# Late loads issued by ScalarE instead of SyncE, and the experts' weighted sum as four SCALAR_TENSOR_TENSORs, in an eight-core macaron block on Trainium2

## The chip, the cores and the metric

The kernel runs on the 8 cores of one Trainium2 chip, two cores for each of the four sequences of the batch. Nothing is exchanged between cores. The metric is the device time of the slowest core, in microseconds (us).

## The reference, cut to what matters

```python
x = x + 0.5 * ffn(layernorm(x))      # layer 0: causal attention, then four experts
x = x + attn(layernorm(x))           # layer 1: attention over all keys, ALiBi, no experts
x = x + 0.5 * ffn(layernorm(x))      # layer 2: the same weights as layer 0

def ffn(x):
    q, k = rms(heads(wq)), rms(heads(wk)); v = heads(wv)          # on h = rms(x), 16 heads of 8
    x = x + (softmax(causal(q @ k.T) * 8**-0.5) @ v) @ wo.T       # features 0..31 keep x
    xf = rms(x)
    wts = top-2 of softmax(xf @ gate_w.T), renormalised, zero elsewhere      # 4 experts
    moe = wts[0]*o0 + wts[1]*o1 + wts[2]*o2 + wts[3]*o3           # features 0..31 set to 0
    return x + moe
```

`x` is 4 x 1024 x 128, float32. `o0` to `o3` are four small feed-forward experts; each is computed for every token and weighted afterwards.

## The kernel before, in words

A core holds one sequence of 1024 tokens as 8 tiles of 128 (for layer 2 it needs only the outputs of its own 4 tiles). A layer goes through its tiles in chunks. The work is cut into named steps `(kind, layer, chunk, ...)`:

- Preparation of a chunk, the steps `p_...`: `p_stats` and `p_norm` (VectorE, GpSimd), `p_turn` (TensorE transposes, ScalarE copies), `p_qk` and `p_v` (projections), in layers 0 and 2 `p_sum`, `p_root`, `p_spread` (the norm of q and k by heads), then `p_split`, in which ScalarE (L1083) and GpSimd (L1467) cut q and k into three bf16 parts. `p_store` (SyncE, L1511) writes the parts to a scratch in HBM in six DMAs, and `stack` (SyncE, L1529) reads them back as the stacks `KS` and `QS`, in which a head's operands lie across 64 partitions.
- Attention of a unit of queries and a group of four heads: `max` (matmul L855, with mask matmuls L858 in layers 0 and 2, and a VectorE reduction L1146), `split` and `turn` (the maxima are turned and written into `QS` by DMA), `score` (matmul L878, exponential on ScalarE L1029), `values` (float32 matmul L899, four instructions of 32 columns each for a tile of keys), `evac` and `out`.
- The end of a chunk, the steps `m_...`: `m_aturn`, `m_ao`, the norm, the gate and routing, the experts `m_gelu` and `m_silu` (matmul L1000), `m_down` for each tile of tokens (matmul L1010 into one PSUM bank, 4 x 96 columns, then VectorE L1356, L1360, L1361), and `m_x`, which adds the result to `X` (L1369).

Six PSUM banks form a ring that all matmul steps share; a bank is free again when its last reader has signalled.

The order of the steps on each engine is not written out by hand. `all_steps()` lists every step with its engine, an assumed duration and what it waits for; `plan()` plays this list in time and, whenever an engine is free, takes the ready step with the greatest `way`: the longest path from the step to the end of the kernel plus a constant by kind (`URGENCY`) and by layer (`PREP_URGENCY`, `DONE_URGENCY`). `RELUCTANCE` is taken off on ScalarE for a step that needs another activation table, `SWITCH_RELUCTANCE` on TensorE for a step that goes from `values` to another kind or back. `LANDING` holds the assumed time from a load's issue to its data. The engines then run their lists in order, with semaphore waits between them.

All loads are issued by SyncE at the start: x in four parts, the early weights, two small tensors, the mask rows of layers 0 and 2 (`keys00`, `rows00`, `keys01`, `rows01`), then five that are needed later: `w_late` (2050 KB, the weights of the experts, the output projections and layer 1) and the mask rows of layer 1 (`keys10`, `rows10`, `keys11`, `rows11`, 256 KB each, 16 partitions). What `m_down` does on VectorE before the change:

```python
dve.tensor_tensor(WD[:, t % 2, :, :], <bank as p e n>, <RT[:, 9, t, :] over n>, ALU.mult).then_inc(sm["v_work"], 1)
dve_waits.wait_ge("v_work", sm, nth["v", s])
link(dve.tensor_reduce(WS[:, t % 2, :], <WD as p n e>, AXX, ALU.add))
link(dve.tensor_tensor(UM[:, t, KEEP0:D], UM[:, t, KEEP0:D], WS[:, t % 2, :], ALU.add))
```

`RT[:, 9, t, e]` is a token's weight for expert e. `link` lets the engine's next instruction wait for this one's end. The bank is given back at the end of the first of the three.

## Time and profile before

| what | value |
|---|---|
| median of 3 runs | 616.17 us (614.53 to 618.31) |
| the profiled execution, its time | 618.75 us |
| its span (slowest core, core 4) | 617.0 us |
| spans of the eight cores | 607.4 to 617.0 us |
| TensorE busy | 562.1 us, 91% |
| VectorE busy | 433.0 us, 70% |
| ScalarE busy | 410.1 us, 66% |
| GpSimd busy | 146.9 us, 24% |

The span runs from the first to the last instruction of a core. The profile comes from one execution, whose time stands beside its span; the other runs were not profiled. PE is TensorE, DVE VectorE, ACT ScalarE, POOL GpSimd and SP SyncE. The granted clock of TensorE is given as a share of 2.4 GHz; 0.50 is 1.2 GHz. Lines such as L855 are lines of the kernel before.

### The profile page before, as it was taken

Reading aid. Unit: us, or ns where it says so; the run is one execution under the profiler, and the core shown is the slowest. Engines: PE = TensorE matmul, PEld = TensorE weight load, DVE = VectorE, ACT = ScalarE, POOL = GpSimd, SP = SyncE. Lnnn points to the kernel's source line nnn. Section 1 sums busy time; section 2 is a strip of 40 time slices with the busy share of each in tenths; the row PEclk is TensorE's granted clock in tenths of the full one; section 3 lists DMA queues with packets and bytes.
Section 4 is the critical chain, followed back from the end, with each engine's and each line's share of the span. In section 5 each row is a group of like instructions: output and inputs, shape, how many; then the busy total and the mean of one; then the engine's idle time right before and its main releaser. Section 6 shows DMA issues by size and latency. Waiting matters only on the chain.

```text
span 617.0 us, 12718 instructions; the slowest of 8 cores (607.4 to 617.0 us)
## 1 busy us (share of the span) xinstructions
PE 562.1 (91%) x4854; PEld 282.9 (46%) x4854; DVE 433.0 (70%) x1080; ACT 410.1 (66%) x766; POOL 146.9 (24%) x407
## 2 busy tenths in 40 slices
PE   3629999999999999999978999999999999999976
PEld 2417445657544544354312232244334545656755
DVE  4317697685999486886569899987796657296433
ACT  2213657857675877688864677679878978838633
POOL 7223342141413022110301011032203224411110
PEclk9555599989999997999988899999999999999998
DMA  8953220012120002100210000001220110300000
GB/s 128 215 131 105 77 78 2 1 36 70 38 71 3 1 2 57 49 2 1 67 38 2 2 2 2 2 3 33 81 62 4 41 40 3 80 2 2 12 5 5
DMA packets 26077, 23.99 MB, mean 39 GB/s; under 512 B 5728, under 2 KB 23424, under 8 KB 25728
## 3 DMA queue, kind: packets, MB, share of 16 engines
q1 hardware_dynamic: 26016, 23.18, 14.9%
q8 instruction: 38, 0.62, 0.4%
q14 instruction: 23, 0.19, 0.1%
HBM read 13.84 MB, written 8.91 MB: 37 GB/s over the span
## 4 chain that ended last, share of the span: by engine, by line
PE 66%; DVE 18%; DMA 6%; ACT 4%; POOL 2%; issue 2%; SPq 2%; POOLq 0%; DVEq 0%; ACTq 0%
PE PS L878 16%; PE PS L899 16%; DVE NM L1146 13%; PE PS L855 9%; PE PS L1000 9%; PE PS L835 4%; PE PS L858 3%; PE PS L1010 3%; DMA QS<-scratch_parts 3%; DMA scratch_parts<-PARTS 2%; ACT EXPS L1029 2%; PE PS L922 2%; PE PS L868 1%; PE PS L942 1%; DVE WS L1360 1%
## 5 line engine op out<-in xcount | busy, mean ns | idle before, releaser
L1146 DVE TENSOR_REDUCE NM<-PS 128x1 f32<-128x512 f32 (+1 forms) x544 | 314.3, 632 | 78.5 <-PE PS L855 42.8
L1029 ACT ACTIVATE EXPS<-PS 128x512 f32<-128x512 f32 x496 | 279.2, 599 | 95.9 <-PE PS L878 91.7
L878 PE MATMUL PS<-QS,KS 64*128 64x256 bf16 (+2 forms) x992 | 193.1, 280 | 7.7 <-DVE NM L1146 3.7
L855 PE MATMUL PS<-KS,QS 64*128 64x512 bf16 (+1 forms) x544 | 160.6, 382 | 18.4 <-DMA QS<-scratch_parts 15.6
L899 PE MATMUL PS<-EXPS,V 128*32 128x256 f32 (+2 forms) x1984 | 159.5, 398 | 1.8 <-ACT EXPS L1029 1.7
L878 PEld LDWEIGHTS PS<-QS,KS 64*128 64x128 bf16 x992 | 62.5, 94 | 147.8 <-issue 56.1
L855 PEld LDWEIGHTS PS<-KS,QS 64*128 64x128 bf16 x544 | 44.1, 97 | 45.2 <-issue 20.7
L899 PEld LDWEIGHTS PS<-EXPS,V 128*32 128x32 f32 x1984 | 40.9, 109 | 48.9 <-issue 35.4
L1000 PE MATMUL PS<-HID,W 128*128 128x256 f32 (+1 forms) x266 | 61.5, 374 | 0.8 <-ACT HID L1114 0.8
L1429 POOL CAST CT<-NM 128x8 bf16<-128x8 f32 (+2 forms) x44 | 8.5, 192 | 198.5 <-DVE NM L1157 98.9
L1415 POOL TENSOR_SCALAR_AFFINE_SELECT EXPS<-EXPS 128x512 f32<-128x512 f32 x48 | 30.7, 641 | 102.9 <-ACT EXPS L1029 96.5
L858 PE MATMUL PS<-negrows,rowsel 64*128 64x128 bf16 x384 | 50.3, 237 | 0.0
L1000 PEld LDWEIGHTS PS<-HID,W 128*128 128x128 f32 x266 | 44.8, 199 | 11.2 <-issue 4.7
L858 PEld LDWEIGHTS PS<-negrows,rowsel 64*128 64x128 bf16 x384 | 36.5, 105 | 12.1 <-issue 1.7
L1037 ACT ACTIVATE OT<-PS 128x256 f32<-128x256 f32 (+2 forms) x44 | 17.8, 407 | 27.3 <-PE PS L899 27.1
L1467 POOL TENSOR_TENSOR SQ<-QK,PARTS 128x256 f32<-128x256 f32 (+1 forms) x24 | 15.0, 630 | 52.3 <-ACT PARTS L1083 52.2
L1114 ACT ACTIVATE HID<-PS 128x512 f32<-128x512 f32 (+2 forms) x42 | 19.3, 505 | 11.8 <-PE PS L1000 11.5
L1029 ACT ACT_TABLE_LOAD x19 | 24.4, 1283 | 0.3
L1010 PE MATMUL PS<-W,HID 128*128 128x96 f32 x192 | 23.3, 278 | 0.5 <-ACT HID L1114 0.5
L1010 PEld LDWEIGHTS PS<-W,HID 128*128 128x128 f32 x192 | 22.0, 192 | 2.2 <-issue 1.3
L1173 DVE COPY CTS<-PS 24x256 bf16<-24x256 bf16 (+3 forms) x44 | 12.6, 286 | 14.2 <-PE PS L868 13.5
L835 PE MATMUL PS<-ident,OT 128*128 128x128 f32 x96 | 19.8, 299 | 1.2 <-ACT OT L1037 0.7
(116 smaller groups left out, 456.0 us busy)
## 6 DMA issues: line engine op xcount, KB each, us to landing
KS<-scratch_parts SPq DMA_DIRECT2D x24, 192.0 KB
scratch_parts<-PARTS SPq DMA_DIRECT2D x20, 192.0 KB, 2.1
QS<-scratch_parts SPq DMA_DIRECT2D x16, 192.0 KB
scratch_parts<-PARTS SPq DMA_DIRECT2D x20, 128.0 KB, 2.0
W<-weights SPq DMA_DIRECT2D x1, 2050.0 KB, 17.4
scratch_parts<-PARTS SPq DMA_DIRECT2D x24, 64.0 KB, 1.7
KS<-key_rows SPq DMA_DIRECT2D x4, 256.0 KB, 14.9
QS<-query_rows SPq DMA_DIRECT2D x4, 256.0 KB, 16.1
```

The lines of the kernel that those rows point to most:

```text
L835: last = pe.transpose(to[:, t * P:(t + 1) * P], source(t), ident[:, :])
L855: last = pe.matmul(to[:, 0:hi - lo], head_of_stack(QS, g, l, j, a, 1), head_of_stack(KS, g, l, j, lo // P, (hi - lo) // P), start=True, st ...
L858: last = pe.matmul(to[:, at - lo:at - lo + P], rowsel[rows_of(g), k, :], negrows[rows_of(g), k, :], start=False, stop=(k == 1))
L878: last = pe.matmul(to[:, k * n * P:(k + 1) * n * P], head_of_stack(KS, g, l, j + k, kt, 1), head_of_stack(QS, g, l, j + k, lo, n), start=T ...
L899: last = pe.matmul(to[32 * j:32 * j + 32, (lo - a0) * P:na * P], V[:, l % 2, kt, VW * h:VW * h + 32], exps(l, u, g, kt)[:, j, :], start=(k ...
L1000: last = pe.matmul(to[:, k * n:(k + 1) * n], wcol(name, at, at + P), rows, start=(i == 0), stop=(i == len(src) - 1))
L1010: last = pe.matmul(to[:, e * OUTW:(e + 1) * OUTW], hidden[:, k, t * P:(t + 1) * P], wcol(f"d{e}", k * D + KEEP0, (k + 1) * D), start=(k == ...
L1029: act.activation(exps(l, u, g, kt)[:, j:j + many, :], ring_bank(s, many * n).rearrange("p (j n) -> p j n", j=many), ACT.Exp).then_inc(sm[" ...
L1037: act.activation(OT[:, i % 2, 0:UNITS[l][u][1] * P], sums_bank(l, u, g), ACT.Copy).then_inc(sm["s_evac"], 1)
L1114: act.activation(m.RAW[name][:, :, 0:n], raw, ACT.Gelu).then_inc(sm["s_gelu"], 1)
L1146: dve.tensor_reduce(NM[:, i % 2, (lo - k0 * P) // BANK, a - a0, j:j + 1], ring_bank(s, hi - lo), AXX, ALU.max, negate=True).then_inc(sm["v ...
L1415: pool.affine_select(out=square, in_=square, compare_op=ALU.is_ge, fill=0.0, base=0, pattern=[[0, 4], [1, P]], channel_multiplier=-1).then ...
```

## The change: who issues five loads, how the weighted sum is formed, and the planner's constants

The last five loads leave SyncE's list and become steps of ScalarE, with an assumed 0.1 us each on ScalarE. Each may be issued only when `rows01`, the last of the early loads, has landed. The products `WD` and sums `WS` go; four SCALAR_TENSOR_TENSORs, each waiting for the one before, read the experts' columns from PSUM and add them to `UM` with the token's weight. `m_x` gets an explicit wait for the last of them. All 42 `URGENCY` constants, the layers' constants, both reluctances and some landing times are other numbers.

```diff
-    "keys00", "rows00", "keys01", "rows01", "w_late", "keys10", "rows10", "keys11", "rows11"]
+    "keys00", "rows00", "keys01", "rows01"]
+LATE_LOADS = ["w_late", "keys10", "rows10", "keys11", "rows11"]
 URGENCY (some of the 42)
-  'load': 41.4, 'max': -1.2, 'score': 33.4, 'values': -10.7, 'p_root': -171.5, 'p_split': -212.8, 'w_late': -91.7
+  'load': -175.4, 'max': -8.3, 'score': 24.0, 'values': 6.1, 'p_root': -320.5, 'p_split': -225.3, 'w_late': 27.7
-RELUCTANCE = 36.0
-PREP_URGENCY = [130.6, 95.8, 9.0]
-DONE_URGENCY = [48.1, -51.3, -2.4]
-SWITCH_RELUCTANCE = 8.3
+RELUCTANCE = 71.6
+PREP_URGENCY = [144.1, 102.8, 27.2]
+DONE_URGENCY = [76.6, 45.8, 71.9]
+SWITCH_RELUCTANCE = 22.1
 LANDING
-  w_late 18.0, keys10 20.0, rows10 21.0, keys11 22.0, rows11 23.0
+  w_late 16.0, keys10 20.0, rows10 20.0, keys11 20.0, rows11 20.0
+    for name in LATE_LOADS:
+        step(("load", name), ("s", 0.1, [("d", ("load", LOADS[-1]))]))
...
+                    if s[0] == "load":
+                        act_waits.wait_ge("d_rows01", sm, 16)
+                        to, source = load_of(s[1])
+                        act.dma_start(to, source).then_inc(sm["d_" + s[1]], 16)
...
-                        dve.tensor_tensor(WD[:, t % 2, :, :], ring_bank(s, E * OUTW).rearrange("p (e n) -> p e n", e=E),
-                                          RT[:, 9, t, :].unsqueeze(2).to_broadcast([P, E, OUTW]), ALU.mult)\
-                            .then_inc(sm["v_work"], 1)
-                        dve_waits.wait_ge("v_work", sm, nth["v", s])
-                        link(dve.tensor_reduce(WS[:, t % 2, :], WD[:, t % 2, :, :].rearrange("p e n -> p n e"), AXX, ALU.add))
-                        link(dve.tensor_tensor(UM[:, t, KEEP0:D], UM[:, t, KEEP0:D], WS[:, t % 2, :], ALU.add))
+                        down, kept = ring_bank(s, E * OUTW), UM[:, t, KEEP0:D]
+                        for e in range(E):
+                            last = dve.scalar_tensor_tensor(kept, down[:, e * OUTW:(e + 1) * OUTW], RT[:, 9, t, e:e + 1], kept,
+                                                            ALU.mult, ALU.add)
+                            if e < E - 1:
+                                link(last)
+                        last.then_inc(sm["v_work"], 1)
                     elif s[0] == "m_x":
...
+                        dve_waits.wait_ge("v_work", sm, latest("v", downs(l, c)))
```

## Rows read from the trace of the kernel before

**Rows 1.** The page: TensorE's busy time, share of the span and instructions.

```profile
PE 562.1 (91%) x4854; PEld 282.9 (46%) x4854; DVE 433.0 (70%) x1080; ACT 410.1 (66%) x766; POOL 146.9 (24%) x407
```

**Rows 2.** Busy time of each engine, clock, DMA share and GB/s by stretch, core 4.

```profile
34.00:43.00 9.00, 0.00 (x0) 0.00 (x0) 0.00 (x0) 2.38 (x7) 3.69 (x6) 0.50 0.56 162
43.00:74.00 31.00, 30.86 (x207) 19.99 (x208) 20.72 (x50) 12.86 (x22) 9.40 (x26) 0.50 0.27 82
74.00:300.00 226.00, 221.47 (x1830) 115.69 (x1826) 175.48 (x438) 163.80 (x297) 57.71 (x145) 0.98 0.11 31
```

**Rows 3.** The chain that ended last, in order of time: start, us, what.

```profile
22.64 11.82 DMA scratch_parts<-PARTS
...
43.14 0.40 PE PS L855 x2
```

**Rows 4.** SyncE's timeline: start, us, the DMAs that it issues.

```profile
6.14 0.42 SPq L1501 DMA_DIRECT2D W<-weights  x1
...
8.36 0.43 SPq L1501 DMA_DIRECT2D QS<-query_rows  x1
19.07 4.08 SPq L1511 DMA_DIRECT2D scratch_parts<-PARTS  x6
34.48 0.83 SPq L1529 DMA_DIRECT2D KS<-scratch_parts  x1
```

**Rows 5.** DMAs issued between 5.7 and 6.5 us: KB each, us to landing.

```profile
W<-weights SPq DMA_DIRECT2D x1, 2050.0 KB, 17.4
...
QS<-query_rows SPq DMA_DIRECT2D x1, 256.0 KB, 11.6
```

**Rows 6.** The last late load, issued at 8.36 us.

```profile
QS<-query_rows SPq DMA_DIRECT2D x1, 256.0 KB, 23.3
```

**Rows 7.** Stores issued between 22 and 23 us.

```profile
scratch_parts<-PARTS SPq DMA_DIRECT2D x2, 64.0 KB, 12.1
```

**Rows 8.** The page: stores of this size in the whole run.

```profile
scratch_parts<-PARTS SPq DMA_DIRECT2D x24, 64.0 KB, 1.7
```

**Rows 9.** ScalarE's timeline around the first stores.

```profile
14.65 1.28 ACT L1067 ACT_TABLE_LOAD   x1
16.62 0.63 ACT L1067 ACTIVATE SQ<-ROOT 128x512 f32<-128x512 f32 x1 [0.68 <-DVE ROOT L1238]
...
34.55 0.72 ACT L1083 ACTIVATE PARTS<-QK 128x256 bf16<-128x256 f32 x2 [8.21 <-DMA scratch_parts<-PARTS]
```

**Rows 10.** The chain at the end of the kernel.

```profile
612.95 0.57 DVE WD L1356
...
614.66 0.29 DVE X L1369
```

**Rows 11.** VectorE by line and form: count, busy us, mean ns, idle before.

```profile
L1244 DVE SCALAR_TENSOR_TENSOR QK<-QK,VEC,PS 128x128 f32<-128x128 f32 x4 | 1.4, 342 | 0.4 <-PE PS L835 0.4
...
L1278 DVE TENSOR_TENSOR UM<-UM,PS 128x96 f32<-128x96 f32 x2 | 0.5, 254 | 1.3 <-PE PS L969 1.3
```

**Rows 12.** The page: the chain's shares of the span by line.

```profile
PE PS L878 16%; PE PS L899 16%; DVE NM L1146 13%; PE PS L855 9%; PE PS L1000 9%; PE PS L835 4%; PE PS L858 3%; PE PS L1010 3%; DMA QS<-scratch_parts 3%; DMA scratch_parts<-PARTS 2%; ACT EXPS L1029 2%; PE PS L922 2%; PE PS L868 1%; PE PS L942 1%; DVE WS L1360 1%
```

**Rows 13.** TensorE's timeline: groups of `values` matmuls and what follows them.

```profile
206.05 0.64 PE L899 MATMUL PS<-EXPS,V 128*32 128x256 f32 x8
206.62 0.39 PE L878 MATMUL PS<-QS,KS 64*128 64x256 bf16 x2
...
212.28 1.07 PE L899 MATMUL PS<-EXPS,V 128*32 128x256 f32 x16
213.28 0.39 PE L878 MATMUL PS<-QS,KS 64*128 64x256 bf16 x2
```

**Rows 14.** TensorE by line: the `values` matmuls of the run.

```profile
L899 PE MATMUL PS<-EXPS,V 128*32 128x256 f32 (+2 forms) x1984 | 159.5, 398 | 1.8 <-ACT EXPS L1029 1.7
```

**Rows 15.** Core 3, the same columns as Rows 2.

```profile
43.00:51.00 8.00, 7.93 (x61) 6.53 (x61) 5.60 (x16) 1.01 (x2) 0.49 (x3) 0.50 0.30 90
51.00:74.00 23.00, 21.91 (x223) 12.08 (x221) 21.38 (x52) 16.75 (x31) 13.97 (x38) 1.00 0.39 113
```

More of the change, by code:

```diff
@@ new lines @@
+    "keys00", "rows00", "keys01", "rows01"]
+LATE_LOADS = ["w_late", "keys10", "rows10", "keys11", "rows11"]
+URGENCY = {'diag': -269.1,
+           'draw': -36.7,
+           'evac': -288.6,
+           'load': -175.4,
+           'm_ao': 101.3,
+           'm_aturn': 178.1,
+           'm_down': 38.7,
+           'm_gate': -0.9,
+           'm_gelu': 22.5,
+           'm_logits': 59.1,
+           'm_norm': 120.6,
+           'm_out': -11.4,
+           'm_rexp': 356.5,
+           'm_rms': 151.6,
+           'm_route': -188.8,
+           'm_silu': 2.5,
+           'm_square': -80.5,
+           'm_u': 59.3,
+           'm_x': 47.9,
+           'm_yturn': 194.3,
+           'max': -8.3,
+           'ones': 175.3,
+           'out': 28.8,
+           'p_norm': 119.9,
+           'p_qk': 424.1,
+           'p_root': -320.5,
+           'p_split': -225.3,
+           'p_spread': 5.8,
+           'p_square': -41.1,
+           'p_stats': 36.7,
+           'p_store': 201.5,
+           'p_sum': -24.1,
+           'p_turn': -9.8,
+           'p_v': -3.3,
+           'rescale': -198.6,
+           'score': 24.0,
+           'split': 54.0,
+           'stack': -244.6,
+           'turn': 8.8,
+           'values': 6.1,
+           'w_early': -160.3,
+           'w_late': 27.7}
@@ L387, in all_steps @@
             ps = {("d", ("stack", l, c)) for c in chunks_over(l, (position(l, a), 1)) + chunks_over(l, (lo // P, n // P))}
-            ps = sorted(ps) + [("d", ("load", f"{k}{l % 2}{e}")) for e in range(2) for k in ("keys", "rows")]
+            ps = sorted(ps) + [("s" if l % 2 else "d", ("load", f"{k}{l % 2}{e}")) for e in range(2) for k in ("keys", "rows")]
             if part == 1:
@@ L762, in macaron_kernel @@
             sm[n] = sem(n)
-        for name in LOADS:
+        for name in LOADS + LATE_LOADS:
             sm["d_" + name] = sem("d_" + name)
```

81 lines of the change are left out of this document (21 added, 60 removed).

## The prediction, made before the changed kernel was run

> **What bounds the kernel now.** I read the shares of busy time first: TensorE is busy for 562.1 of 617.0 us, so no other engine can be the bound over the whole run [rows 1]. Then the stretches of core 4: up to 43 us TensorE mostly waits (nothing at all from 34 to 43 us), from 43 to 74 us it is busy for 30.9 of 31 us, and from 74 to 300 us for 221.5 of 226 us [rows 2]. So the kernel has a start in which something other than TensorE sets the time, and behind it a long part in which a microsecond is worth a microsecond of TensorE. What comes in earlier at 43 us comes out earlier at the end, as long as TensorE stays as full.
>
> What sets the start is in the chain: the last store of the first chunk's parts takes 11.82 us to land, and the first `max` matmul starts at 43.14 us [rows 3]. SyncE issues the stores from 19.07 to 23.1 us and can issue the first read of a stack only at 34.48 us, when they have landed [rows 4]. Why do they take so long? `rows01`, issued just ahead of the 6.14 us of `w_late`, lands 11.6 us later, about 17.3 us; `w_late` 17.4 us after its issue, at 23.5 us [rows 4, 5]; the last late load, issued at 8.36 us, 23.3 us later, at 31.7 us [rows 4, 6]. Two stores issued at about 22 us land 12.1 us later, at about 34.3 us [rows 7]; the same kind of store takes 1.7 us over the run [rows 8]. They land just behind the last load: the trace reads as one queue, served in order.
>
> **Part 1: the loads leave the queue ahead of the stores.** Removed from SyncE: five issues, 0.42 us each in the first and last rows [rows 4]; worth nothing there, as SyncE then has nothing to do until 19.07 us. The gain is in the 10.4 us (12.1 less 1.7) that the stores wait.
>
> The upper bound of the gain: nothing ahead of the stores and nothing beside them. The last one, issued at 22.64 us [rows 3], lands at 24.3 us, ten us earlier, and the first `max` too: 10.1 us.
>
> Two things eat into it. First, ScalarE must wait for `rows01` at 17.3 us, then issue five DMAs. At SyncE's 0.42 us that is 2.1 us, until 19.4 us (the planner assumes 0.5 us for all five). Queued behind it on ScalarE is `p_root`, which started at 16.62 us, with its table load of 1.28 us that was hidden at 14.65 us [rows 9]; behind `p_root` wait TensorE's transposes of `p_spread`, `p_split`, GpSimd's half of the splits and SyncE's stores. By the assumed durations, `p_root` becomes ready at about the time at which `rows01` is assumed to be in (both near 13.6 us), so either order is possible. If the loads come first, the stores come up to 4.1 us later (19.4 + 1.3 against 16.6); if they come behind the splits, they come no later. POOL's list is not passed.
>
> Second, the bytes have to be moved all the same. The late loads need 14.4 us of the DMA engines (17.3 to 31.7 us), the stores 2.8 us (31.7 to 34.5 us), the reads of the stack up to 5.0 us (share 0.56 of 34 to 43 us [rows 2]). The trace shows one queue only, never two side by side, so I bound it. With even shares and loads ahead of `p_root`: last store issued at 26.7, landed at 26.7 + 1.7 + 2.8 = 31.2 us, the stack up to 2.7 us slower by the loads that are left, the first `max` at 31.2 + 8.7 + 2.7 = 42.6 us, a gain of 0.5. With the loads behind the splits: 22.64 + 1.7 + 2.8 = 27.1, plus 8.7 and at most 5.0, 40.8 us, a gain of 2.3. If the loads are served first in either queue: they begin 2.1 us later than now and `p_root` waits too, so the start is up to 3.6 us later than now. So between -10.1 and +3.6. I take -3.5 us: near the even shares, somewhat towards the free bound, since each mask load touches 16 partitions only and moves slowly (four of 256 KB from 23.5 to 31.7 us, 2 us each), and a store need not wait for the same place.
>
> In the Trainium skill, DMA: Bandwidth & Descriptors, section Queues, rings and completion order, says that SyncE and ScalarE own a ring each on the same DMA engines and that an engine goes round its rings packet by packet; the order of landings above agrees with one ring served in order, and no run here has two.
>
> `w_late` lands later than at 23.5 us. The VectorE step that scales it waits in VectorE's list with `p_sum` and `p_spread` of the second chunk behind it. It must be late by several us before that counts, as the second chunk's splits waited for the stores anyway (8.21 us [rows 9]); I set it to nothing. If that cover is gone, it costs what the landing lags behind the planner's 16 us.
>
> **Part 2: four additions from PSUM.** A tile costs 1.71 us now (612.95 to 614.66 us) [rows 10]. A SCALAR_TENSOR_TENSOR of 128x96 from PSUM isn't in the trace. The nearest rows are the TENSOR_TENSOR of 128x96 from PSUM at 254 ns and the SCALAR_TENSOR_TENSOR of 128x128 from PSUM at 342 ns [rows 11]. With 0.03 us between two dependent ones, four cost 1.14 to 1.49 us; I take 0.28 each, 1.24 us, since the columns are those of the first. It saves 0.47 us a tile (0.22 to 0.57). There are 12 tiles. The old sum has 1% of the chain, about 6.2 us at 0.82 each, some 7 tiles [rows 12]; in the middle TensorE is full beside it, at the end it is not. I count half of them: 3.5 x 0.47 = 1.6 us (bounds: 0.2, the last tile alone, and 6.8, all twelve). The bank is held for 1.24 instead of 0.57 us, which the other five of the ring hide; 0.67 us a tile if they are full. The wait of `m_x` costs nothing: the last addition stands ahead of it on the same engine.
>
> **Part 3: another order.** All priorities change, so all lists do. What can be priced is the grouping of `values`. A group of 16 matmuls takes 1.00 us until the next kind starts (212.28 to 213.28), one of 8 takes 0.57 [rows 13]; eight more cost 0.43, so that entering the kind costs 0.14 us. Eights are the common size; 1984 such matmuls [rows 14] make about 248 groups and 35 us. Leaving `values` for a score is now encouraged by 35.8 (44.1 of urgency less 8.3), then discouraged by 4.2; entering it is discouraged by 52.4, then by 40.0. The first makes groups longer, the second lets them start with fewer ready. I take 18 groups fewer, -2.5 us. The bounds are -17 us (half as many groups) and +17 us (half of the eights fall apart into fours, 124 groups more).
>
> **The sum**, against the profiled execution: 618.75 - 3.5 - 1.6 - 2.5 = 611.15 us. That execution is 2.6 us above the median of the runs shown (616.17), so 608.6 us.
>
> **The rivals.** (a) *The start gains nothing.* ScalarE's wait and the loads beside the stores take back what the queue gave. For it: the 14.4 us of loads fall into the same 25 us in any case, and ScalarE's list is short of slack there. Against it: stores need only 2.8 us of the engines and now wait 10.4. Time: 618.75 - 1.6 - 2.5 - 2.6 = 612.1 us. The Trainium skill, DMA: Bandwidth & Descriptors, section Issuing engines are not separate DMA queues, speaks for this rival: DMAs from several engines interleave on the same DMA engines, and spreading them saves only the issue time; by that rule the start stays where it is.
>
> (b) *The clock comes back early.* The granted clock is 0.50, 1.2 GHz, from 43 to 74 us on core 4 [rows 2]; on core 3, with the same work, it rose to 1.00, 2.4 GHz, at 51 us [rows 15], and core 3's span is 607.4 against 617.0 us. If TensorE is fed sooner and all eight cores rise so, the slowest core gains up to 9.6 us on top: 599.0 us. Against it: on core 4 the engine was full for 31 us before the rise, so being busy did not bring it quickly, and the slowest of eight counts.
>
> (c) *Slower: `values` falls apart.* The lower bar to enter it makes TensorE take each tile of keys as soon as its exponentials are there. 124 more groups at 0.14 are +17.4 us; with 5.1 us gained by the other two parts 628.5 us. It decides from 5.1 / 0.14 = 36 more groups on. Against it: the stay bonus has grown too, and VectorE, at 20.7 of 31 us, has room early [rows 2].
>
> (d) *The loads don't move in effect*: ScalarE reaches them so late or so early that the stores see the same queue of bytes and `w_late` stalls VectorE: about 614 us.
>
> **How the numbers follow.** My forecast has 0.42 (own range 603 to 615), (a) 0.25, (b) 0.12, (c) 0.16, (d) 0.05. The range of 598 to 622 takes in the bounds of parts 1 and 2 and half of those of part 3; left out are most of (c) and a little below (b), under 2 in 10. A change of 1% (610.0 and 622.3 us) is about what a measurement of this kernel can tell from none. Faster by more: two thirds of the forecast, (b), and a quarter of (a), 0.47; slower by more: most of (c) and a little of the rest, 0.16; within, 0.37.
>
> **What would show it.** Part 1: the stores' time to landing in the first 30 us (12 us now; 3 to 6 by me), SyncE's first stack read at about 30 us, the first `max` near 39.6 us, `p_root` up to 4 us later; `w_late` landing after 25 us. If the first `max` is at 43 us, (a). Part 2: twelve times four SCALAR_TENSOR_TENSORs of 128x96 at 0.25 to 0.34 us, 1.15 to 1.5 us a tile. Part 3: fewer than 248 groups of `values`; more than 284 mean (c). I would be wrong outright if TensorE's busy time changed by more than 10 us, or if idle time appeared behind 43 us, in the hand-over between layers above all, where a changed order of the preparations can open a gap that no row of before prices.

## The result, and the profile after

The changed kernel takes 622.24 us (median of 6 runs, 621.82 to 626.34); the kernel before, run beside it, 617.19 us (6 runs, 614.53 to 620.09). The ratio is 1.0072, with a 95% interval of 1.0042 to 1.0102: 0.4 to 1.0% slower, where 1.2% faster was forecast. At 622.24 us it lies just outside the stated range of 598 to 622 us. Medians below are of all executions of a kernel; an execution in which one half of the chip ran slow at a lower clock is left out of the ratios, so that a median and its ratio need not match to the last tenth. All lines below are lines of the changed kernel unless another is named (score L896, `max` L873, `values` L917, stores L1525, first stack read L1543).

The page first; it answers to [rows 1]. TensorE has the same 4854 instructions and is busy 5 us longer, VectorE 2.5 us less. Below it are the page's two DMA queues, which were one before; 3.15 MB in 272 packets is ScalarE's.

```profile
PE 567.1 (91%) x4854; PEld 290.4 (47%) x4854; DVE 430.5 (69%) x1092; ACT 417.6 (67%) x772; POOL 145.6 (23%) x407
...
q1 hardware_dynamic: 25744, 20.03, 12.5%
q10 hardware_dynamic: 272, 3.15, 2.4%
```

ScalarE's timeline on the slowest core (3) answers to [rows 9]. The five issues begin when `rows01` has landed; the fourth of them takes 0.64 us here, and 1.33 to 1.74 us on cores 1, 2, 4 and 7. The table load stands behind them, exposed, and `p_root` starts at 20.89 us instead of 16.62.

```profile
15.24 0.38 ACT L1037 ACTIVATE V<-PS 128x256 f32<-128x256 f32 x1 [1.31 <-PE PS L948]
17.09 0.40 ACTq L1043 DMA_DIRECT2D W<-weights  x1
...
18.45 0.64 ACTq L1043 DMA_DIRECT2D KS<-key_rows  x1
19.12 0.44 ACTq L1043 DMA_DIRECT2D QS<-query_rows  x1
19.59 1.28 ACT L1089 ACT_TABLE_LOAD   x1 [3.96 <-issue]
20.89 0.63 ACT L1089 ACTIVATE SQ<-ROOT 128x512 f32<-128x512 f32 x1
```

SyncE's timeline on the same core answers to [rows 4]. The stores are issued 4.2 us later than before, and the first stack read comes 3.8 us later (38.30 against 34.48). So the stores still take 10 to 11 us to land.

```profile
23.32 4.78 SPq L1525 DMA_DIRECT2D scratch_parts<-PARTS  x6
38.30 0.83 SPq L1543 DMA_DIRECT2D KS<-scratch_parts  x1
```

The times to landing, answering to [rows 5 to 7], for DMAs issued at 17.1, 19.1 and 26.5 to 28.2 us:

```profile
W<-weights ACTq DMA_DIRECT2D x1, 2050.0 KB, 12.2
...
QS<-query_rows ACTq DMA_DIRECT2D x1, 256.0 KB, 17.2
...
scratch_parts<-PARTS SPq DMA_DIRECT2D x2, 64.0 KB, 10.6
```

The last late load lands at 19.1 + 17.2 = 36.3 us, the last store at 38.3: still just behind the loads, though on another queue. What the queues moved from 23 to 31 us, and then from 31 to 33 us (packets, MB, share; q1 is SyncE's with the stores, q10 ScalarE's with the loads):

```profile
q10 hardware_dynamic: 130, 1.25, 106.2%
...
q10 hardware_dynamic: 25, 0.15, 59.9%
q1 hardware_dynamic: 181, 0.09, 28.0%
```

The stores were issued from 23.32 us on, and until 31.3 us not one of their packets moved. On core 3 the first `max` starts at 47.12 us, 4.0 us later than the 43.14 of [rows 3]; over the eight cores it is 45.2 to 48.95 us, against 41.7 to 43.65.

From there on the cores part. The list of cores (span, mean clock), shortened:

```profile
core 0: 602.7 us, clock 0.943
...
core 3: 619.8 us, clock 0.989
...
core 6: 613.9 us, clock 0.925
core 7: 605.9 us, clock 0.958
```

Six of eight cores end at 602.2 to 608.7 us, where the eight of before ended at 607.4 to 617.0, although they start 3 to 5 us later. Core 3 and core 6 do not. The recorded clock is of no use on core 3 (0.989 over a span in which its matmuls are slow), so I read the matmuls' own durations: the scores of one form, issued from 80 to 105 us, first on core 3, then on core 0 (min/median/max in ns).

```profile
L896 PE MATMUL PS<-QS,KS x26: 389/417/418, 79.8 to 104.1; 64*128 64x256 bf16 x26
```

```profile
L896 PE MATMUL PS<-QS,KS x34: 269/274/280, 84.5 to 105.0; 64*128 64x256 bf16 x34
```

The same matmul takes 417 ns on core 3 and 274 on core 0: 1.2 and 2.4 GHz. By these durations the slow level ends at 73.5 us on core 0 and at 111.9 us on core 3, 38 us later; core 3's span is 17.1 us longer. TensorE is busy for all of 74 to 112 us on both cores.

The end of the chain answers to [rows 10], VectorE's line to [rows 11]: four additions and `m_x` behind them, from 616.03 to 617.44 us, 1.41 us where the old sum took 1.71; one addition is 318 ns.

```profile
616.03 0.33 DVE UM L1380
...
617.44 0.29 DVE X L1393
```

```profile
L1380 DVE SCALAR_TENSOR_TENSOR UM<-PS,RT,UM 128x96 f32<-128x96 f32 x48 | 15.3, 318 | 14.6 <-PE PS L1028 13.3
```

So three things were to be explained: the start that came later and not earlier, the late rise of the clock on some cores, and a net loss with a tail that became shorter. The three parts of the change can be run apart. "Ratio" below is always to the kernel before on the same chip, with its 95% interval.

### The profile page after: what moved, and what is told of

Its sections match the earlier page's. It is cut to its first block, busy times and chain, and to the rows that moved or that the text cites. A ratio compares the mean times of both kernels' runs of the same rounds, so it can differ in the third digit from the quotient of the medians.

```text
span 619.8 us, 12762 instructions; the slowest of 8 cores (602.2 to 619.8 us)
## 1 busy us (share of the span) xinstructions
PE 567.1 (91%) x4854; PEld 290.4 (47%) x4854; DVE 430.5 (69%) x1092; ACT 417.6 (67%) x772; POOL 145.6 (23%) x407
## 3 DMA queue, kind: packets, MB, share of 16 engines
q10 hardware_dynamic: 272, 3.15, 2.4%
## 4 chain that ended last, share of the span: by engine, by line
PE 73%; DVE 11%; DMA 7%; SPq 3%; ACT 3%; issue 2%; POOL 1%; ACTq 0%; POOLq 0%; DVEq 0%
PE PS L917 19%; PE PS L896 18%; PE PS L873 11%; DVE NM L1168 9%; PE PS L1018 8%; PE PS L853 5%; PE PS L1028 4%; DMA QS<-scratch_parts 3%; PE PS L876 3%; DMA scratch_parts<-PARTS 2%; DMA QS<-query_rows 2%; PE PS L940 2%; PE PS L886 1%; SPq L1543 1%; ACT EXPS L1051 1%
## 5 line engine op out<-in xcount | busy, mean ns | idle before, releaser
L896 PE MATMUL PS<-QS,KS 64*128 64x256 bf16 (+2 forms) x992 | 193.6, 282 | 5.9 <-DVE NM L1168 2.9
L873 PE MATMUL PS<-KS,QS 64*128 64x512 bf16 (+1 forms) x544 | 168.2, 388 | 15.8 <-DMA QS<-scratch_parts 14.9
L917 PE MATMUL PS<-EXPS,V 128*32 128x256 f32 (+2 forms) x1984 | 161.6, 403 | 1.4 <-ACT EXPS L1051 1.3
L896 PEld LDWEIGHTS PS<-QS,KS 64*128 64x128 bf16 x992 | 64.2, 95 | 141.1 <-issue 48.3
L873 PEld LDWEIGHTS PS<-KS,QS 64*128 64x128 bf16 x544 | 46.4, 98 | 39.5 <-issue 19.0
L917 PEld LDWEIGHTS PS<-EXPS,V 128*32 128x32 f32 x1984 | 40.7, 110 | 49.3 <-issue 38.0
L1018 PE MATMUL PS<-HID,W 128*128 128x256 f32 (+1 forms) x266 | 59.8, 373 | 1.9 <-ACT HID L1136 1.6
L876 PE MATMUL PS<-negrows,rowsel 64*128 64x128 bf16 x384 | 55.8, 247 | 0.0
L876 PEld LDWEIGHTS PS<-negrows,rowsel 64*128 64x128 bf16 x384 | 39.9, 109 | 15.9 <-issue 6.7
L1380 DVE SCALAR_TENSOR_TENSOR UM<-PS,RT,UM 128x96 f32<-128x96 f32 x48 | 15.3, 318 | 14.6 <-PE PS L1028 13.3
```

Source lines behind the costliest of these rows:

```text
L873: last = pe.matmul(to[:, 0:hi - lo], head_of_stack(QS, g, l, j, a, 1), head_of_stack(KS, g, l, j, lo // P, (hi - lo) // P), start=True, st ...
L876: last = pe.matmul(to[:, at - lo:at - lo + P], rowsel[rows_of(g), k, :], negrows[rows_of(g), k, :], start=False, stop=(k == 1))
L896: last = pe.matmul(to[:, k * n * P:(k + 1) * n * P], head_of_stack(KS, g, l, j + k, kt, 1), head_of_stack(QS, g, l, j + k, lo, n), start=T ...
L917: last = pe.matmul(to[32 * j:32 * j + 32, (lo - a0) * P:na * P], V[:, l % 2, kt, VW * h:VW * h + 32], exps(l, u, g, kt)[:, j, :], start=(k ...
L1018: last = pe.matmul(to[:, k * n:(k + 1) * n], wcol(name, at, at + P), rows, start=(i == 0), stop=(i == len(src) - 1))
```

## The experiments

### The parts apart

| loads | order | sum | ratio (interval) | kernel |
|---|---|---|---|---|
| SyncE | before | four additions | 0.9956 (0.993 to 0.9983) | e4 |
| SyncE | new | old | 0.9997 (0.996 to 1.0033) | e8 |
| SyncE | new | four additions | 0.9954 (0.992 to 0.9988) | e1 |
| ScalarE | before | old | 1.0071 (1.0038 to 1.0104) | e14 |
| ScalarE | new | old | 1.0109 (1.0062 to 1.0156) | e3 |
| ScalarE | new | four additions | 1.0072 (1.0042 to 1.0102) | the changed kernel |

**The loads back on SyncE (e1).** The changed kernel, but:

```diff
+        late = [("load", n) for n in LATE_LOADS]
+        order["s"] = [s for s in order["s"] if s not in late]
+        at = order["d"].index(("load", "rows01")) + 1
+        order["d"][at:at] = late
```

> The changed kernel with one thing undone: the five late loads are issued by SyncE right behind rows01, without a wait; all other lists as in the changed kernel. Theory A (the start of the changed kernel is late because ScalarE waits for rows01, issues five DMAs and loads its table with p_root behind them, and because the DMA engines serve the stores behind the loads whichever queue issued them): the first max of the cores comes back from 45 to 49 us to 42 to 44 us, the stores still take 11 to 12 us, and every core ends about 4 us earlier. Theory B (the late rise of TensorE's clock on one or two cores is what makes the slowest core slow, and it has to do with the changed order or the late start): if it has to do with the start, the cores that end above 612 us go and the time is about 600 us; if with the order, the slowest core stays near 616 us.

Measured: 617.47 us, the stores issued from 18.91 us and landed 12.0 us later, first stack read 33.84 us, first `max` 42.5 to 45.0 us. The start is that of before again. Against the changed kernel it is 1.2% by the ratios. Theory B's part on the start is refuted: cores 0 and 6 still leave the slow level late, at 86.7 and 91.6 us, and end at 608.6 and 612.2 us.

**The order alone (e8).** The same with the old sum; only the planner's constants differ from the kernel before.

> The kernel before with the changed kernel's order alone: late loads on SyncE as before, the old weighted sum with its two buffers, the new constants and so the new lists. Theory A (the new order is worth something behind the start): cores whose clock rises by 77 us end at 604 to 608 us, against 607 to 617 us before. Rival: the order is worth nothing and the gain of those cores is that of the four additions: they end as before, 610 to 614 us.

Measured: 620.11 us, ratio 0.9997, and over all nothing: the interval holds 1, and it leaves no room for more than 0.4% either way. Core by core it is not nothing. A core of e1 (core 3, span 599.7 us) and one of e4 below (core 7, 609.5 us) have the same loads, sum and mean recorded clock (0.946) and differ in the order. From the first `max` to the end, TensorE's columns first:

```profile
42.96:599.70 556.74, 535.32 (x4798) 272.66 (x4798) 417.80 (x1051) 406.23 (x747) 126.07 (x358) 0.96 0.11 30
```

```profile
42.83:609.50 566.67, 539.73 (x4798) 268.06 (x4798) 415.51 (x1051) 398.69 (x741) 126.76 (x358) 0.96 0.10 30
```

With the new order TensorE waits for 21.4 us of this stretch, with the old one for 26.9. It is so on every core: 21.1 to 23.5 us in e1, e8, e16 and the changed kernel, 24.6 to 27.9 us in the kernel before, e4, e14 and e15. The new order does feed TensorE better, by 4 to 5 us. The other 4.4 us between the two cores are busy time, and their cause is not shown.

**The sum alone (e4).** The kernel before with the four additions of the diff ahead and the wait of `m_x`.

> The kernel before with the four dependent additions alone; order and loads as before. By the prediction 1.6 us less than before (0.2 to 6.8); by the rival 5 us or more less, if the twelve sums stand in TensorE's way in the middle of the kernel too. Time 611 to 615 us.

Measured: 616.18 us, 0.44% less, 2.7 us. The sum is the only part that gains over all, and it gains as much with the new order (e1 against e8, 0.43%; the changed kernel against e3, 0.37%).

**The loads alone (e14).** The kernel before, its order word for word, with the five loads issued by ScalarE:

```diff
+        late = [("load", n) for n in ("w_late", "keys10", "rows10", "keys11", "rows11")]
+        order["d"] = [s for s in order["d"] if s not in late]
+        at = order["s"].index(("p_root", 0, 0))
+        order["s"][at:at] = late
```

> The kernel before with one thing changed: its five late loads are issued by ScalarE just ahead of the first p_root, with the wait for rows01; order, constants and sum as before. Theory A (the loads cost what the start shows, and the order has nothing to do with it): p_root 4 us later, first stores issued at 23 us and landed 10 to 11 us after issue, first max 4 us later (45.5 to 48 us), slowest core 3.5 to 5 us above before, ratio 1.006 to 1.008. Rival B (the later start sets off late clock rises whatever the order): rises behind 85 us on two or more cores, ratio 1.010 to 1.013. Rival C (the order of before takes the shift up elsewhere): ratio 1.000 to 1.005.

Measured: 621.82 us, ratio 1.0071, which is 4.4 us. First `max` at 44.4 to 49.05 us, and all eight cores leave the slow level by 80 us. That is theory A: what the start loses is what the kernel loses. ScalarE's timeline on the slowest core (5); one of the issues holds it for 1.85 us:

```profile
17.67 0.39 ACTq L1046 DMA_DIRECT2D W<-weights  x1
...
19.02 1.85 ACTq L1046 DMA_DIRECT2D KS<-key_rows  x1
20.90 0.45 ACTq L1046 DMA_DIRECT2D QS<-query_rows  x1
21.38 1.28 ACT L1092 ACT_TABLE_LOAD   x1 [6.15 <-issue]
```

**The old sum in the changed kernel (e3).**

> The changed kernel with the sum of before (product buffer, strided sum), its lists and loads as they are. Theory A (the sum is worth what its instructions save, and only where TensorE waits for it): the slowest core 0.5 to 2.5 us above the changed kernel's 622.2, so 622.7 to 624.7 us; VectorE busy some 2.5 us more; the tail from the last m_down matmul to the store 0.3 to 0.4 us longer; the first max at 45 to 49 us as in the changed kernel. Rival B (holding the PSUM bank for all four additions costs TensorE more than the saved VectorE time): 618 to 621.5 us, less idle TensorE time behind m_down than in the changed kernel. A late clock rise on one or more cores would be there in either case and hides a difference of 1 us in the slowest core; then the cores with a rise by 77 us are to be compared.

Measured: 625.93 us, ratio 1.0109; theory A, by the ratios 0.37% or 2.3 us above the changed kernel. The loads on ScalarE cost 1.1 to 1.2% with the new order (e3 against e8, the changed kernel against e1) and 0.7% with the old. The intervals overlap, so I do not call that a difference.

### What the stores wait for

**No wait for `rows01` (e13).** ScalarE's loads wait for `keys00` in its place.

```diff
-                        act_waits.wait_ge("d_rows01", sm, 16)
+                        act_waits.wait_ge("d_keys00", sm, 16)
```

> The changed kernel, but ScalarE's loads wait for keys00, which lands earlier, in place of rows01; the five loads stand at the same place in its list. It splits the 4 us by which p_root comes later into the wait and the issues. Theory A (the wait is 1.4 us of idle time at 15.6 to 17.1 us, the issues with the table load behind them the rest): issues begin up to 1.5 us sooner, p_root at 19.4 to 20.5 us, first max 0.5 to 1.5 us sooner than in the changed kernel (45 to 49), slowest core 619 to 622.5 us. Rival B (the wait is not what costs, the bytes are, and they land at the same time as before): first max unchanged within 0.5 us. Rival C (the loads now lie beside the early loads and hold back x or the early weights): rows01 lands later by over 1 us and the first max later than in the changed kernel.

Measured: 623.53 us, ratio 1.0092 (1.0063 to 1.0121). On the slowest core (5) the issues begin at 15.05 us, 2.0 us sooner, but one now takes 1.83 us and `p_root` starts at 20.15 us, only 0.7 us sooner; the first stack read at 37.63 us is 0.7 us sooner as well. That core is not typical. Over the eight cores `p_root` starts at 19.1 to 20.8 us instead of 20.1 to 22.7, and the first `max` comes at 42.3 to 47.1 us instead of 45.2 to 48.95, about 2 us sooner in the median. Theory A in the start, and nothing of it in the time: cores 3 and 5 stay at the slow level until 99 and 100 us, and they are the slowest. So, by the medians, the wait for `rows01` is about half of what the start loses; the time of this run does not show it.

**The loads on ScalarE, but behind the splits (e2).** `p_root` and the splits of the first chunk go first, as the prediction's better case had it.

```diff
+        at = order["s"].index(("p_split", 0, 0, 1, 2)) + 1
+        order["s"][at:at] = late
```

> The changed kernel with the five late loads still on ScalarE, but behind the last split of the first chunk, so that the stores are issued first. Theory A (bytes are served in order of issue, over both queues): the stores land within 2 to 4 us of their issue, SyncE issues the first stack read near 25 us, but the stack's bytes then wait behind the loads, which need 14 us: first max at 38 to 42 us, 5 to 8 us earlier than in the changed kernel. Rival (two queues share): stores and stack are slowed by half, first max at 36 to 38 us. If the loads hold up the stack by their whole length, 42 us or later.

Measured: 626.25 us, ratio 1.0114 (1.0078 to 1.015). The stores come at 18.57 us, early; the loads at 19.96 to 22.3 us. Times to landing of stores issued at 18 to 19, at 20 to 20.9, and at 21 to 22.3 us, slowest core (3):

```profile
scratch_parts<-PARTS SPq DMA_DIRECT2D x1, 192.0 KB, 2.5
...
scratch_parts<-PARTS SPq DMA_DIRECT2D x2, 128.0 KB, 11.7
...
scratch_parts<-PARTS SPq DMA_DIRECT2D x2, 64.0 KB, 20.8
```

The middle line is the mean of two: one of these stores, issued just ahead of the loads, landed 3.9 us after its issue, the other, issued at 20.40 us and so behind `w_late`, 19.5 us after it. So three stores pass, and the three issued after the first load take 19.5 to 21.1 us, behind loads that stand in another queue. The first `max` comes at 49.0 to 52.1 us. And the DMA queues of that core from 22 to 24 us, from 28 to 32 us and from 32 to 36 us, the last with the sizes of all packets:

```profile
q10 hardware_dynamic: 29, 0.48, 94.5%
...
q10 hardware_dynamic: 64, 0.67, 118.1%
q1 hardware_dynamic: 62, 0.03, 7.1%
...
DMA packets 100, 0.44 MB, mean 109 GB/s; under 512 B 25, under 2 KB 75, under 8 KB 75
q10 hardware_dynamic: 50, 0.41, 81.5%
q1 hardware_dynamic: 50, 0.03, 7.6%
```

First nothing of the stores at all; then about as many packets of one queue as of the other, 62 to 64 and 50 to 50. But 25 of the loads' 50 packets are the full ones, of 16 KB, and the other 25 are under 512 B, while a packet of the stores holds 0.5 KB. So "even" means 0.03 MB against 0.67. The Trainium skill, DMA: Bandwidth & Descriptors, section Queues, rings and completion order, has it that an engine goes round its rings packet by packet; the counts of this run agree from 28 us on. The profile does not tell the 16 engines apart, so that turns on one of them cannot be counted. The stores of a chunk are 768 KB, some 1500 packets; all the loads of ScalarE's queue are 272 packets. Packet against packet, at most 272 of 1500 can pass before the loads are through.

Such turns are not what holds the stores up in the changed kernel. There nothing of theirs moves for 8.0 us (6.6 to 8.0 us over the eight cores), and when they start, the loads are nearly through: 181 packets to 25 from 31 to 33 us. Why a second queue stands still first, for 3.7 to 5.1 us in e2 as well, stays open.

My expectations for this run and some later ones say "served in order of issue". For the stores of the changed kernel that comes nearly true; in e2 the counts show that it is not the rule behind it.

### Taking the loads out of the way

**w_late behind the first stack, the mask loads behind the fourth (e5).** SyncE issues them; VectorE's scaling of `w_late` is moved to just ahead of the first `out`.

```diff
+        at = order["d"].index(("stack", 0, 0)) + 1
+        order["d"][at:at] = late[0:1]
+        at = order["d"].index(("stack", 0, 3)) + 1
+        order["d"][at:at] = late[1:]
+        order["v"].remove(("w_late",))
+        order["v"].insert(order["v"].index(("out", 0, 0, 0)), ("w_late",))
```

> The changed kernel with the late loads moved on SyncE: w_late right behind the reads of the first stack, the mask rows of layer 1 behind those of the last stack of layer 0; the scaling of w_late on VectorE behind the first units' maxima. Theory A (bytes are served in order of issue over both queues): the first chunk's stores land 2 to 4 us after their issue, the first stack is read from 25 us, first max at 32 to 35 us, 12 to 14 us earlier than in the changed kernel, and every undisturbed core ends about 592 us; the slowest, by its clock, 10 us earlier too, 608 to 612 us. Rival (the first chunks' own traffic is the limit): first max at 38 us or later, less than 5 us gained against the loads in their old place.

Measured: 618.39 us, ratio 0.9992 (0.9964 to 1.0021). The start does what theory A says, first `max` at 33.95 to 36.3 us. But later TensorE waits, on the slowest core (7), 10.4 us for the turned maxima, up to 98.87 us. What holds them up are the four mask loads, issued right ahead of them in one block. SyncE's timeline there, and below it the transfer in the chain:

```profile
79.79 0.56 SPq L1523 DMA_DIRECT2D KS<-key_rows  x1
...
81.31 0.49 SPq L1523 DMA_DIRECT2D QS<-query_rows  x1
82.02 7.60 SPq L1564 DMA_DIRECT2D QS<-CTS  x2
```

```profile
82.02 16.80 DMA QS<-CTS
```

The maxima, 6 KB, land 16.8 us after their issue. `w_late`, which now stands ahead of the second chunk's stores, makes these take up to 11 us, but TensorE does not wait for it: from the first `max` to this place it has no wait of over 1.5 us. The clock falls again during the wait: on each of the eight cores the recorded low level begins while TensorE stands idle there, and lasts until 96 to 102 us, on core 7 until 113. Nine us gained, all given back.

**The same in the kernel before, with the four additions (e9).**

> The kernel before with the four additions and with the late loads placed on SyncE as in the run above. Theory A: first max at 32 to 35 us instead of 42 to 44, the clock rises some 30 us later on all cores or sooner, and the time is 8 to 10 us under the kernel with the additions alone: 606 to 608 us. Rival: what is gained before the first max is lost to waiting for the second chunk, whose stores now stand behind w_late: 612 us or more.

Measured: 624.55 us, ratio 1.0099 (1.0072 to 1.0127); the same wait for the maxima behind the mask loads (8 to 11 us over the eight cores, 10.3 on the slowest), and on every core a second stretch of slow clock that begins in it and ends between 97 and 114 us. It is not the new order that spoils this placing.

**All five behind the second stack (e6).**

> The changed kernel, its five late loads on SyncE behind the second chunk's stack read instead of on ScalarE, and the scaling of w_late on VectorE moved to just ahead of the first out step. Theory A (DMA engines serve in order of issue; whatever stands ahead of a store delays it): stores of both first chunks land 2 to 5 us after their issue, first max at 33 to 37 us, second chunk's first stack read some 10 us sooner than the 43 us it had with w_late ahead of it, and none of the waits of 10 us for the turned maxima in QS; the loads then lie beside the maxima and their cost is hidden until the first out step. Slowest core 606 to 616 us. Rival B (the early start is given back whatever the place, because TensorE then runs at half clock for as long from its first matmul, and a second fall comes at 85 to 100 us): slowest core 616 to 622 us, first max early, and half clock stretches behind 85 us on most cores. Rival C (w_late now comes too late for out and the experts): TensorE idle by over 5 us behind W at 60 to 80 us, above 620 us.

Measured: 623.28 us, ratio 1.0019 (0.9972 to 1.0065), first `max` 32.6 to 35.0 us. The expectation that the wait for the maxima would go was wrong; it grew to 14.5 us. The chain of the slowest core (3) has a transfer of 6 KB:

```profile
44.75 22.35 DMA QS<-CTS
```

It was issued behind 3 MB of loads and landed 22.35 us later, and the third chunk's stores, issued ahead of it, 17.3 us after theirs. From 44 to 60 us TensorE is busy for 8.69 of 16 us.

**The mask loads alone, one at a time (e15).** `w_late` stays where it was before the change. The four mask loads (1 MB), not needed before layer 1, go singly behind four turned maxima. Order of before, four additions.

```diff
+        for name, spot in (("keys10", ("turn", 0, 1, 3)), ("rows10", ("turn", 0, 2, 0)),
+                           ("keys11", ("turn", 0, 2, 1)), ("rows11", ("turn", 0, 2, 3))):
+            order["d"].remove(("load", name))
+            order["d"].insert(order["d"].index(spot) + 1, ("load", name))
```

> The kernel before with the four SCALAR_TENSOR_TENSORs (616.2, ratio 0.9956 when run alone), w_late where it was, and the four mask loads of layer 1 issued singly by SyncE behind four turned maxima between 75 and 150 us of the plan. Theory A (what lies ahead of the stores in the order of issue costs its bytes): the last store lands 8 us sooner, at about 26 us, first stack read at 26 to 27 us, first max at 34 to 37 us, no long wait for QS<-CTS (under 3 us each), slowest core 606 to 611 us, ratio 0.980 to 0.990. Rival B (the earlier start is given back by TensorE's clock, which falls a second time at 90 to 120 us as in the kernels with all loads moved): first max as in A, ratio 0.992 to 1.003.

Measured: 606.91 us (603.71 to 609.31), ratio 0.9838 (0.9796 to 0.9879), 1.6% faster than before. SyncE's timeline on the slowest core (0):

```profile
18.44 3.66 SPq L1515 DMA_DIRECT2D scratch_parts<-PARTS  x6
25.80 0.82 SPq L1533 DMA_DIRECT2D KS<-scratch_parts  x1
...
88.30 0.42 SPq L1505 DMA_DIRECT2D KS<-key_rows  x1
115.44 0.79 SPq L1546 DMA_DIRECT2D QS<-CTS  x1
116.27 0.44 SPq L1505 DMA_DIRECT2D QS<-query_rows  x1
```

The stack is read at 25.80 us instead of 34.48; first `max` 33.4 to 34.85 us; TensorE's only wait of more than 0.5 us between 30 and 200 us is the 5.7 us for the first stack. All cores leave the slow level at 58 to 65 us, and their spans are 599.1 to 607.5 us. A start that is 8.7 us earlier is worth 7.3 us at the end (0.9838 against e4's 0.9956). As the start here is as early as in e5, `w_late` ahead of the stores costs next to nothing; the mask loads were what they waited for.

**The same with the new order (e16).**

> The same placing in the changed kernel: all five late loads back on SyncE, w_late right behind rows01 and the four mask loads singly behind four turned maxima. Theory A: first max at 34 to 37 us, slowest core 602 to 611 us, ratio 0.975 to 0.990. Rival B (given back by the clock, with late rises or second falls on some cores as with this order so far): ratio 0.992 to 1.005, spread of the cores' spans over 10 us.

Measured: 613.21 us, ratio 0.9895 (0.9846 to 0.9944). Better than the changed kernel by 1.8%, worse than e15 by 0.6%, with intervals that overlap a little. Its cores 0 and 3 have a recorded clock, and the stretch from 62 to 98 us shows what the level is worth, first core 0 (span 605.0 us), then core 3 (595.3 us):

```profile
62.00:98.00 36.00, 36.00 (x220) 14.53 (x218) 21.29 (x42) 14.63 (x29) 10.27 (x26) 0.51 0.16 46
```

```profile
62.00:98.00 36.00, 36.00 (x317) 19.58 (x312) 30.16 (x77) 26.76 (x50) 13.27 (x33) 1.00 0.19 53
```

TensorE is busy all 36 us on both; core 3 gets 317 matmuls done, core 0 only 220, though not all of the same kinds. Four of the eight cores (0, 1, 4, 5) stay at the low level until 93 to 99 us and end at 599.7 to 611.5; three (2, 3, 6) leave it at 61.0 to 69.2 and end at 590.7 to 595.3, the lowest spans of any profile here.

### Is it the new order at the start or behind?

Two kernels with loads on SyncE and four additions play the planner with one set of constants until 90 us of its plan and with the other from there on.

**Old until 90 us, then new (e10).**

> Loads on SyncE as before and the four additions; the planner works with the constants of before until 90 us of its own time and with the changed ones from there. Theory B (the late rise of TensorE's clock comes with the changed order of the first 100 us, and the gain of 10 us or more on undisturbed cores with the order behind it): no core has its clock rise later than 78 us, the cores lie close together, and the slowest is 8 to 12 us faster than in the kernel with the additions alone: 604 to 609 us. Rival (the late rise is chance, or hangs on the whole order): one or more cores rise after 85 us and the slowest is 614 us or more. Second rival (the gain comes in the first 100 us): 614 to 617 us with all cores on time.

Measured: 618.17 us, ratio 0.9991 (0.9971 to 1.0012). All eight cores leave the slow level by 72.7 us and their spans lie within 10.4 us of each other, so the late rise is gone. But there is no gain: every core has slow stretches at about 240 to 256 and 360 to 375 us, which neither the changed kernel has nor, but for two cores near 230 us, the kernel before.

**New until 90 us, then old (e11).**

> The reverse: the changed constants until 90 us of the planner's time, those of before from there; loads on SyncE, four additions. Theory B: one or more cores of each execution rise after 80 us, as in the changed kernel, and the slowest core ends at 620 us or later, since the gain behind is missing as well. Rival: as the kernel before, 614 to 618 us, with rises by 78 us.

Measured: 652.71 us, ratio 1.054 (1.0501 to 1.0579). Four of eight cores rise behind 84 us. On all eight cores the clock is at the low level again for 34 to 41 us between 522 and 581 us, with TensorE busy, which no other kernel here shows. Why is open: a plan spliced in this way is bad in itself, and one can't read from it what the later order is worth.

**The old order until 90 us with e5's placing (e12).**

> The spliced order (constants of before until 90 us of the plan, those of the changed kernel behind), four SCALAR_TENSOR_TENSORs, w_late on SyncE behind the first stack read and the mask loads of layer 1 behind the fourth, the scaling of w_late later. Theory A (early start and the late order's gain add up): first max 33 to 37 us, slowest core 608 to 616 us. Rival B (the clock falls a second time at 90 to 120 us and w_late ahead of the second chunk's stores makes TensorE wait for the turned maxima, as in the two kernels so placed before): 618 to 626 us, with half clock again on most cores behind 90 us.

Measured: 626.1 us, ratio 1.0128 (1.0073 to 1.0182), as rival B has it, but for the load that it blames. All cores leave the slow level at 60 to 65 us and all fall back, in a wait of 7 to 11 us for the turned maxima; these stand behind the mask loads, as in e5 and e9. So in all three kernels the second fall came with that wait, and the early start as such is not shown to cause it (e15 starts as early and has none before 116 us).

## Why the prediction was wrong

**What bounds the kernel** held: everything up to the first `max` is not TensorE's, and behind it the engine is full. e15 confirms that an earlier start comes out at the end (7.3 of 8.7 us), if nothing is put in front of later transfers.

**Part 1 is the step that failed.** It took -3.5 us "near the even shares" from bounds of -10.1 and +3.6. Measured: first `max` 4.0 us later on the slowest core, and 4.4 us on the time when done alone (e14). That is the bound named "the loads are served first in either queue", and a little past it. Three terms were wrong:

- The shares. The sum went by even shares of the bytes. In the changed kernel the stores got no share at all for their first 8 us, and landed when the loads were through; in e2 they got even shares of the packets, which is 0.03 MB against 0.67. The stores' 12.1 us of waiting went to 10.6 us, not to 3 to 6. The sentence that I cited from the Trainium skill said packets; I read it as even shares without counting. The packets' sizes could have been read in the trace of before.
- ScalarE. The prediction put its delay at up to 4.1 us and half discounted it with an order that might be kinder. It came in full: 4.3 us. An issue is not always 0.42 us either: 0.38 to 0.64 on this core, 1.33 to 1.74 for the fourth load on four others. And putting the loads behind the splits, which the sum priced as a gain of 2.3, brings the first `max` to 49.0 to 52.1 us (e2), since it lets the second half of the stores run into them.
- The loads' length. The bound of +3.6 counted with 14.4 us for them. From their first issue to the last landing they took 19.2 us (17.1 to 36.3), so that the start could come out a little past the bound.

The forecast of -3.5 us lay below both cases that the sum had worked out with even shares (-0.5 and -2.3). The reason given for going further, that the mask loads touch few partitions, was no price, and it pointed the wrong way: with them out of the way, e15's stores land 4.2 to 4.8 us after their issue.

What would have been right here: a store that is issued while the loads are under way lands when the loads are nearly through, whichever queue each is in (e2, e14, the changed kernel); and the loads now begin at 17.1 us, when ScalarE's wait ends, and not when the engines are free. Rival (a), the start gains nothing, was the nearer case and still too kind. The Trainium skill, DMA: Bandwidth & Descriptors, section Issuing engines are not separate DMA queues, spoke for it; here the second engine did not even save issue time, as SyncE had nothing else to issue.

**Part 2 was right in sign and size** of the whole and wrong in both terms. An addition is 318 ns and not 280; a tile costs 1.41 us, 0.30 less than before and not 0.47. But alone it gave 2.7 us (interval 1.0 to 4.3) where 1.6 was forecast, which is nine tiles at 0.30 and not three and a half. I read the chain's 1% as the number of tiles that count; the cores are bound by the sum at more places than the one chain shows, or the interval's lower end is the truth. The held bank cost nothing that any run shows.

**Part 3 failed in its mechanism.** A group "x8" is a single `values` step, four heads at two instructions each. In the planner's lists both orders have 248 steps in 234 groups. The kernel issues four matmuls a step, and a float32 one shows as two instructions: 248 steps of 8 are the 1984. A step cannot fall apart, so rival (c) could not happen, and the gain of 2.5 us for fewer groups did not; both were priced from a row that I had misread. What the order does is something else: on the slowest core nothing (e8 against before, e1 against e4), because on some cores it comes with a late rise of the clock, and on the cores without one a gain: in e1 five cores end at 598.7 to 600.1 us, in e4 only one below 607.5. 4 to 5 us of it are waits of TensorE that are gone.

**The clock.** Rival (b) asked whether it would come back early. It was there to be seen that cores with the same work differ by 23 us in when it rises [rows 2, 15]. I drew from it that a gain was possible and not that a loss was. In the profiles the order of the steps at the start separates the two cases cleanly. The seven kernels with the old order there (before, e4, e9, e10, e12, e14, e15) leave the slow level within 32 us of the first `max` on all 56 cores. Each of the ten with the new one has at least one core that leaves it for good only 49 us or more behind its first `max` (49 in e1, 54 in e13, 64 or 65 in e8, e11, e16 and the changed kernel). The mean clocks of all executions say the same: a core below 0.925 is found in 11 of 12 executions of e1, 9 of 12 of e8 and 5 of 6 of the changed kernel, but in 1 of 34 of the kernel before, 1 of 12 of e4, and in none of the 9 of e14 and the 6 of e15. Why the order does this stays open. TensorE was full in the slow stretches of both kinds, and the same list of instructions gave both on different cores of one run.

**The sum of the parts** then is +4.4 (loads), -2.7 (sum) and 0 (order): +1.7 us, 0.3%. Measured was 0.7% (0.4 to 1.0). That the order's part is 0 is a balance, of TensorE's waits gone and of the clock. The remaining 0.4% lies within the intervals of the parts; whether the loads and the new order make each other worse is not settled.

## What to carry to other kernels

Moving a transfer to another engine's queue did not take it out of the way of others here: ask how many packets stand on each side and how large they are, and move the transfer in time instead. Four loads that nobody needs before layer 1, spread over gaps in which nothing small follows them closely, gave 1.2%, while the same four in one block made the next small transfer take 16.8 us, and all five in one block 22.35. `w_late` behind the first stack with the mask loads spread was not run. Count what a group in the timeline is made of before you price groups, and where cores with the same work differ by more than the gain you forecast, forecast the slowest of them.

## What the runs showed of the hardware

- Two hardware queues with work on the same DMA engines moved about equal numbers of packets over 4 us, 62 to 64 and 50 to 50 (e2), with packets of 0.5 KB on one side and of 16 KB and under 512 B on the other. But for the first 6.6 to 8.0 us after the stores' issue none of their packets moved in the changed kernel while the loads did, and in e2 the stores stood still for 3.7 to 5.1 us.
- Issuing a DMA from ScalarE took 0.38 to 0.64 us as a rule; of five large ones in a row one often took longer, 1.33 to 1.74 us for the fourth on four cores of the changed kernel, and 1.10 to 2.36 us for the second on six cores of e13.
- Four 256 KB loads in a block made a 6 KB transfer behind them on the same queue take 16.8 us (e5), and TensorE's clock fell during the wait for it.
- A dependent SCALAR_TENSOR_TENSOR of 128x96 that reads PSUM takes 318 ns, with 0.03 us to the next; a TENSOR_TENSOR of the same columns took 254 ns.
- On cores with the same instructions, all with a full TensorE, the clock's low level ended between 51 and 74 us in the kernel before and between 73 and 112 us in the changed one. The slow level cost 31% of the matmuls in one stretch (220 against 317 in 36 us, of mixed kinds). On core 3 of the changed kernel the record says 0.989 while its matmuls run at half speed: durations are the safer reading.
